# Two-layer graph attention on eight cores: where the second layer's weights are loaded, what fills TensorE's gaps, and how the last tiles are normalised

### Which function is being tuned?

```python
# layer 0: h = x, adjacency mask adj > 0
Wh_l = leaky_relu(h @ W_l, 0.2); Wh_r = leaky_relu(h @ W_r, 0.2)     # per head
e = Wh_l @ a + swapaxes(Wh_r @ a)                                    # [H, N, N]
att = softmax(where(adj > 0, e, -9e15), axis=-1)
x = layernorm(x + elu(att @ Wh_r))
# layer 1
h = einsum('bnf,hfo->bhno', x, W)
e = leaky_relu(s1[:, None] + s2[None, :], 0.2)                       # s1 = h@a1, s2 = h@a2
attn = softmax(where(adj > 0, e, -9e15), axis=-1)
x = layernorm(x + concat_heads(attn @ h))
```

### Which lines change?

- The four W_rows tiles get a place of their own, that of `at8` (the mask of the second graph in bytes, which GpSimd's `narrow` writes later). Their load is issued behind the last x tile and four row tiles instead of behind the sixth x tile. Their split into high and low parts moves from about 19 us to the end of the first layer, and `narrow` waits for it.
- The first two adjacency loads are issued ahead of three W_r splits instead of behind them, and the early lists of all engines have a new order.
- Fillers in `first0`: 3 and 8 transposes of the identity become 4 and 2 matmuls of 512 columns. Six transposes are new ahead of the second graph's first projection in the second layer.
- The maxima are spread with a broadcast column times the identity; the step that made a diagonal, its tile and the tile of ones are gone.
- The end: `moments1` (ACT's statistics of tiles 0 to 3 of the second graph) is gone, and VectorE's `stats1` does these four tiles. `finish1` is cut into `finish1` and `close1`. The last four tiles go in the order 6, 7, 4, 5, and VectorE normalises two of them (7 and 5) instead of one.

```diff
-        w1_raw = x_res[:, 0:KC, :]
+        w1_raw = w1_in[:, :, :]          # w1_in has the place of at8
     "sync": (
-        "load_w0 load_xt*2 load_w0*3 load_xt*3 load_w1 load_xt*11 load_rows*4 store_x1*3 ...
+        "load_w0 load_xt*2 load_w0*3 load_xt*14 load_rows*4 load_w1 store_x1*3 ...
     "scalar": (
-        "load_w0 split_x*2 load_w0*3 split_x*2 leaky*2 load_adj*2 split_x leaky split_w1 ...
+        "load_w0 split_x*2 load_adj*2 load_w0*3 split_x leaky split_x leaky split_x*2 load_adj ...
             def narrow(b, u):
+                if u == 0:
+                    pool.wait_ge(w1_ready, 1)
             def first0(_, __):
-                    keep_busy((3, 8)[n])
+                    keep_warm((4, 2)[n], ps_xt_flat)
+            def keep_warm(times, y):
+                for _ in range(times):
+                    pe.matmul(y, xT_hi[0][:, 0, :], w0_hi[:, 0, :], start=True, stop=True)
             def turn_top(n):
-                dve.wait_ge(top_one_ready, n + 1)
-                dve.tensor_scalar(top_diag[0:H, :], ident[0:H, 0:H], top_one[0:H, :], None, ALU.mult).then_inc(top_diag_ready, 1)
             def spread_top(n):
-                pe.wait_ge(top_diag_ready, n + 1)
-                pe.matmul(ps_top[n][:, P:P + H], ones_sq[:, :], top_diag[:, :], start=True, stop=True).then_inc(top_spread, 1)
+                pe.wait_ge(top_one_ready, n + 1)
+                pe.matmul(ps_top[n][:, P:P + H], top_one[:, :].broadcast_to([P, P]), ident[:, 0:H], start=True, stop=True).then_inc(top_spread, 1)
             def project1(b, j):
+                if m == T:
+                    pe.wait_ge(elu_ready, B * T)
+                    keep_busy(6, ps_four[:, 2, 0:P])
     "vector": (
-        ... "gates*5 total1 shift1 gates*4 total1 gated1*2 total1 finish1 most1 gated1 most1*2 gated1 total1 finish1 "
-        "shift1 rest1*3 most1 rest1 shift1*2 norm_last "),
+        ... "gates*3 stats1*2 gates total1 stats1*2 gates total1 gates*2 most1*2 gated1*2 shift1 finish1 close1 most1*2 "
+        "gated1 total1 gated1 shift1 finish1 total1 close1 rest1*4 shift1*2 norm_last*2 "),
-            def moments1(b, t):
-                act.wait_ge(res_ready, b * U + U - 4)
-                r, scratch = x_res[:, slot(b, t), :], rows_in[t % 2][:, :]
-                pair = mv_last[t // 2]
-                act.activation(scratch, r, ACT.Copy, scale=-1.0 / D, accum_out=pair[:, t % 2, 0:1]).then_inc(shift_ready, 1)
-                act.wait_ge(shift_ready, t + 1)
-                act.activation(scratch, r, ACT.Square, bias=pair[:, t % 2, 0:1], accum_out=pair[:, t % 2, 1:2]).then_inc(spread_ready, 1)
+            def rank(b, t):
+                return (B + b) * T + (TH + (t - TH + 2) % TH if b == B - 1 and t >= TH else t)
```

More of the change, by code:

```diff
@@ L22 @@
     "tensor": (
[13 rows of a table removed]
-    "scalar": (
-        "load_w0 split_x*2 load_w0*3 split_x*2 leaky*2 load_adj*2 split_x leaky split_w1 split_x*2 leaky*2 load_adj "
-        "split_x leaky load_adj split_x*2 load_adj*2 leaky*2 split_x load_adj split_x*2 spread_top0 load_adj weigh0 "
-        "leaky weigh0 load_adj leaky split_x*2 leaky weigh0 leaky weigh0 load_adj*2 split_x weigh0 leaky weigh0 leaky "
[2 rows of a table removed]
[13 rows of a table added]
+    "scalar": (
+        "load_w0 split_x*2 load_adj*2 load_w0*3 split_x leaky split_x leaky split_x*2 load_adj leaky*2 load_adj "
+        "split_x*3 load_adj leaky*2 load_adj leaky*2 split_x*3 load_adj*2 split_x spread_top0 leaky weigh0 split_x "
+        "load_adj leaky weigh0 split_x leaky weigh0 load_adj weigh0*2 load_adj leaky split_x leaky weigh0 load_adj*2 "
[2 rows of a table added]
         "elu*2 scores1 split_x1 scores1 norm0 split_x1 norm0 scores1 split_x1 norm0*2 scores1 split_x1 scores1*2 "
@@ L54 @@
         "divide1 all1 evict1*4 all1 split_xw evict1 divide1 all1 evict1*2 norm1 all1 weigh1 evict1 split_xw all1 "
[4 rows of a table removed]
[4 rows of a table added]
     "vector": (
[7 rows of a table removed]
+        "load_w0 split_x*2 load_w0*3 split_x*2 mask split_x mask score split_x*2 score*2 mask split_x*2 mask score*2 "
+        "split_x score split_x score*2 mask top0 mask split_x turn_top0 spread_top0 split_x mask weigh0 split_x mask "
+        "split_x weigh0*3 mask*2 score split_x divide0 mask weigh0*2 score mask score divide0*2 score*2 divide0*2 mask "
[4 rows of a table added]
         "shift0 divide0 low0*2 elu split_x1 elu low0 split_x1 low0 split_x1 elu*2 stats0*2 split_x1 stats0*2 shift0 "
@@ L113, in streams @@
         "load_residual": second,
-        "store1": tiles[:-2] + [(1, 7), (1, 6)],
+        "store1": tiles[:-4] + [(1, 6), (1, 7), (1, 4), (1, 5)],
         "leaky": tiles,
@@ L141, in streams @@
         "at_conv": second,
-        "norm1": [(0, 0), (0, 1), (0, 2), (0, 3), (0, 4), (0, 5), (0, 6), (0, 7), (1, 0), (1, 1), (1, 2), (1, 3), (1, 4), (1, 5), (1, 6)],
-        "moments1": [(1, 0), (1, 1), (1, 2), (1, 3)],
+        "norm1": [(0, 0), (0, 1), (0, 2), (0, 3), (0, 4), (0, 5), (0, 6), (0, 7), (1, 0), (1, 1), (1, 2), (1, 3), (1, 6), (1, 4)],
         "score": tiles,
@@ L157, in streams @@
         "total1": units,
-        "stats1": first,
+        "stats1": first + [(1, t) for t in range(TH)],
         "shift1": [(0, 0), (0, 1), (0, 2), (0, 3), (1, 0), (1, 1), (1, 2), (1, 3)],
@@ L161, in streams @@
         "finish1": [(1, 14), (1, 15)],
-        "most1": [(1, 4), (1, 5), (1, 6), (1, 7)],
-        "rest1": [(1, 4), (1, 5), (1, 6), (1, 7)],
-        "norm_last": [(1, 7)],
+        "close1": [(1, 14), (1, 15)],
+        "most1": [(1, 6), (1, 7), (1, 4), (1, 5)],
+        "rest1": [(1, 6), (1, 7), (1, 4), (1, 5)],
+        "norm_last": [(1, 7), (1, 5)],
         "first0": [(0, 0)],
@@ L199, in program @@
         at32 = sb("at32", [P, T, N], F32R)
+        with ExitStack() as shared:
+            w1_in = shared.enter_context(nc.sbuf_tensor("w1_in", [P, KC, D], F32))
         at8 = sb("at8", [P, T, N], U8)
@@ L216, in program @@
         top_in = sb("top_in", [P, P], F32)
-        top_diag = sb("top_diag", [P, H], F32)
         top_one = sb("top_one", [P, 1], F32)
-        ones_sq = sb("ones_sq", [P, P], F32)
         s_cols = sb("s_cols", [P, (T - 1) * SC + P], F32)
@@ L233, in program @@
         stats_last = sb("stats_last", [P, TH, 2, 6], F32)
-        mv_last = [sb(f"mv_last{i}", [P, 2, 2], F32) for i in range(2)]
         mhalf = sb("mhalf", [P, 2], F32)
@@ L326, in program @@
         top_one_ready = sem("top_one_ready")
-        top_diag_ready = sem("top_diag_ready")
         top_spread = sem("top_spread")
@@ L343, in program @@
         mv_ready = sem("mv_ready")
-        shift_ready = sem("shift_ready")
-        spread_ready = sem("spread_ready")
         most_ready = sem("most_ready")
@@ L430, in gated_sum @@
             return ps_o[M // 2 % 2][:, M % 2, :]
[L432 to L439, removed]
         def evictions(m):
@@ L512, in norm1 @@
             def norm1(b, t):
-                if b == B - 1 and t == T - 1:
-                    sp.wait_ge(last_normed, 1)
+                n = rank(b, t)
+                if b == B - 1 and t >= TH and t % 2:
+                    sp.wait_ge(last_normed, 1 if t == T - 1 else 2)
                 else:
-                    sp.wait_ge(normed, (B + b) * T + t + 1)
+                    sp.wait_ge(normed, n + 1 - (b == B - 1 and t == TH))
                 sp.dma_start(out[b].rearrange("(p t) f -> p t f", t=T)[:, t, :], x_res[:, slot(b, t), :]
@@ L534, in _ @@
             pool.memset(mhalf[:, :], -0.5).then_inc(const_ready, 1)
-            pool.memset(ones_sq[:, :], 1.0).then_inc(const_ready, 1)
             pool.memset(s_cols[:, :], 0.0).then_inc(const_ready, 1)
             pool.memset(top_in[:, :], 0.0).then_inc(const_ready, 1)
-            pool.memset(top_diag[:, :], 0.0).then_inc(const_ready, 1)
+            pool.memset(top_one[:, :], 0.0).then_inc(const_ready, 1)
             pool.wait_ge(w0_ready, KC)
@@ L545, in _ @@
                                    pattern=[[-1, H], [0, P]], channel_multiplier=1).then_inc(pick_raw_ready, 1)
-            pool.wait_ge(const_ready, 6)
+            pool.wait_ge(const_ready, 5)
             pool.wait_ge(a_loaded, 16)
@@ L580, in scale_of_norm @@
                 i = g % 3
-                pair = moments(g)
-                if pair in mv_last:
-                    pool.wait_ge(spread_ready, 2 * mv_last.index(pair) + 2)
-                    pool.tensor_scalar(pair[:, :, 1], pair[:, :, 1], 1.0 / D, EPS, ALU.mult, ALU.add).then_inc(var_ready, 1)
-                else:
-                    pool.wait_ge(mv_ready, counted(2 * g + 2))
-                    pool.tensor_scalar(pair[:, :, 1], pair[:, :, 1], EPS, 1.0, ALU.add, ALU.mult).then_inc(var_ready, 1)
+                pair = mv[i]
+                pool.wait_ge(mv_ready, 2 * g + 2)
+                pool.tensor_scalar(pair[:, :, 1], pair[:, :, 1], EPS, 1.0, ALU.add, ALU.mult).then_inc(var_ready, 1)
                 pool.wait_ge(var_ready, g + 1)
@@ L739, in norm1 @@
```

(39 more changed lines are left out.)

### What did one profiled run look like?

How to read it: one execution, slowest core, us unless ns; L and a number is a source line. 1 busy time by engine, 2 the same in 40 slices (tenths; PEclk the granted TensorE clock), 3 DMA queues, 4 the chain that set the end, 5 groups by cost and what they waited for, 6 DMA issues and landing times.

```text
span 380.6 us, 7829 instructions; the slowest of 8 cores (378.0 to 380.6 us)
## 1 busy us (share of the span) xinstructions
PE 363.2 (95%) x2775; PEld 350.0 (92%) x2775; DVE 319.7 (84%) x594; ACT 257.9 (68%) x716; POOL 297.6 (78%) x283
## 2 busy tenths in 40 slices
PE   7998999999999998999999999999999999999980
PEld 5787779999999998999999999999999999999980
DVE  2376778997878786699999998999999999998974
ACT  4353452259355563663678789699999888978994
POOL 1525478587677997989699799998999999988772
PEclk9999999999999999999999999999999999999997
DMA  8879745526386445230000000000000520000005
GB/s 202 232 227 228 237 150 167 126 98 220 127 198 219 151 142 164 83 84 0 3 3 2 0 2 0 3 3 0 3 2 28 143 54 29 29 28 29 1 29 193
DMA packets 16454, 34.61 MB, mean 91 GB/s; under 512 B 1952, under 2 KB 1952, under 8 KB 16416
## 3 DMA queue, kind: packets, MB, share of 16 engines
q1 hardware_dynamic: 14112, 25.73, 22.3%
q10 hardware_dynamic: 2304, 8.39, 8.0%
HBM read 25.72 MB, written 8.39 MB: 90 GB/s over the span
## 4 chain that ended last, share of the span: by engine, by line
PE 77%; DVE 12%; DMA 5%; issue 2%; ACT 2%; POOL 1%; ACTq 0%; SPq 0%; DVEq 0%; POOLq 0%
PE ps_four L1279 14%; PE ps_pair L1255 14%; PE ps_y L1279 13%; PE ps_y L1182 9%; DVE gate L1031 7%; PE ps_pair L1182 4%; DMA hh<-adjT 4%; PE ps_four L1155 2%; PE ps_y L1206 2%; PE ps_y L1213 2%; PE ps_y L1212 2%; PE ps_y L1214 2%; PE ps_y L1207 2%; PE ps_y L1208 2%; PE ps_four L1157 2%; PE ps_four L1156 2%
## 5 line engine op out<-in xcount | busy, mean ns | idle before, releaser
L1031 DVE SCALAR_TENSOR_TENSOR gate<-ps_four,fac,at 128x512 fp32r<-128x512 f32 x256 | 171.6, 741 | 6.4 <-PE ps_y L1279 6.0
L1255 PE MATMUL ps_pair<-xs,at 128*128 128x260 f32 x512 | 73.6, 286 | 0.0
L1279 PE MATMUL ps_four<-xs,gate 128*128 128x260 f32 x512 | 68.5, 283 | 0.2 <-DVE gate L1031 0.2
L1255 PEld LDWEIGHTS ps_pair<-xs,at 128*128 128x128 f32 x512 | 67.0, 188 | 0.7
L1279 PE MATMUL ps_y<-xs,gate 128*128 128x260 f32 x496 | 67.5, 282 | 0.0
L1279 PEld LDWEIGHTS ps_four<-xs,gate 128*128 128x128 f32 x512 | 64.6, 188 | 0.6 <-DVE gate L1031 0.5
L1279 PEld LDWEIGHTS ps_y<-xs,gate 128*128 128x128 f32 x496 | 63.8, 188 | 0.6
L819 ACT ACTIVATE ax<-ps_pair,fac 128x130 f32<-128x130 f32 x128 | 40.5, 374 | 18.2 <-PE ps_pair L1255 17.7
L646 POOL TENSOR_TENSOR ev<-ev,ax 128x520 f32<-128x520 f32 (+1 forms) x32 | 37.9, 1185 | 7.6 <-ACT ax L819 3.3
L629 POOL TENSOR_TENSOR xs<-xw,xs 128x1040 fp32r<-128x1040 f32 x16 | 36.0, 2249 | 3.7 <-ACT xs L804 3.7
L643 POOL TENSOR_TENSOR ev<-ev 128x520 f32<-128x520 f32 (+1 forms) x32 | 35.0, 1093 | 0.9 <-ACT ev L842 0.9
(11 more groups left out here) (159 smaller groups left out, 846.9 us busy)
## 6 DMA issues: line engine op xcount, KB each, us to landing
hh<-adjT ACTq DMA_DIRECT2D x16, 512.0 KB, 5.0
x_res<-x_scratch SPq DMA_DIRECT2D x24, 256.0 KB, 4.1
hh<-xT SPq DMA_DIRECT2D x16, 256.0 KB, 6.0
x_res<-x SPq DMA_DIRECT2D x16, 256.0 KB, 3.1
x_scratch<-x_res SPq DMA_DIRECT2D x16, 256.0 KB, 2.5
out<-x_res SPq DMA_DIRECT2D x16, 256.0 KB, 2.5
x_res<-W_r SPq DMA_DIRECT2D x4, 256.0 KB, 6.1
x_res<-W_rows SPq DMA_DIRECT2D x4, 256.0 KB, 6.6
```

What stands on the lines that cost most here:

```text
L1031: ins = dve.scalar_tensor_tensor(out=gate[m % 2][:, u, :], in0=ps_b[m % 2], scalar=fac[b][:, 0, u, h:h + 1], in1=at32[:, u, half * NH:(hal ...
L1255: mm = pe.matmul(ps_ax[:, 0:4 * C], at32[:, u, c * P:(c + 1) * P], xs[:, s:s + 2, u, 2:4, :].rearrange("p s a c -> p s (a c)"), start=(u = ...
L1279: mm = pe.matmul(gated_sum(M)[:, 0:4 * C], gate[m % 2][:, u, i * P:(i + 1) * P], xs[:, (b * H + h) % Q, u, :, :].rearrange("p a c -> p (a ...
```

### How long did it take before?

| what | us |
|---|---|
| time, median of 3 (lowest to highest) | 386.67 (386.0 to 388.1) |
| time of the profiled execution | 382.76 |
| span of the profiled core 6 (all cores 378.0 to 380.6) | 380.6 |
| PE busy, share of the span | 363.2, 95% |
| DVE busy | 319.7, 84% |
| ACT busy, POOL busy | 257.9, 297.6 |
| mean busy share of the DMA engines, 0 to 40 us | 0.81 to 0.87 |

### Faster or slower?

Run time stayed within half a per cent, up by 0.26%.

| kernel, and the runs of before that it is compared with | median us | ratio to before (95% interval) |
|---|---|---|
| after, first chip, 12 runs (before 386.5) | 387.44 | 1.0026 (1.0013 to 1.0038) |
| after, run again on another chip, 8 runs (before 384.05) | 386.22 | 1.0055 (1.0036 to 1.0074) |

The change made the kernel slower by 0.3 to 0.55%. The medians take in all executions; the ratios leave out some of over 398 us, in which a die of the chip was disturbed. The profiled execution of before that stands above was a quick one (382.76 us, where the twelve runs beside the kernel after had a median of 386.5), so its distance to the profile after, 387.35 us, overstates the change.

The account below looks back on a forecast made before the run. TensorE was taken to bound the kernel, busy for 363.2 of 380.6 us with unchanged work. The terms 0.5 + 1.0 + 0.3 + 1.0 - 0.4 gave 2.4 us saved, so 384.3 us, range 382.0 to 387.0.

Parts of the forecast that it names:

- With 1 MB out of the early transfers the adjacency tiles land sooner and the stalls go: 1.0 us.: Early first layer: moving 1 MB of weights later lands adjacency tiles sooner, removing most of 0.98 us and smaller stalls, about 1.0 us.
- 0.98 us stall: Near the start, TensorE stood 0.98 us for a split that sat behind a mask and its adjacency load.
- Two matmuls instead of eight transposes: 0.5 us.: Start of TensorE: two 512-column matmuls at about 0.23 us each replace eight transposes (1.03 us), saving about 0.5 us.
- The diagonal step and the warmer clock: 0.3 us.: The diagonal step and a warmer clock before the second graph's projection are worth about 0.3 us together.
- The end: 1.0 us.: After the last matmul: sharing norms with VectorE and moving a 0.51 us statistic ahead saves about 1.0 us.
- The four statistics on VectorE cost 0.4 us.: VectorE takes four tiles' statistics, an estimated 3 us, in a stretch where it is nearly full; 0.4 us reaches TensorE.
- feared loss of over 3 us: Late gated sums: statistics wait in VectorE's fixed list, the last gates come over 3 us later and TensorE waits for them.
- 388.7 us: Time forecast for the strongest slower case, in which late gates on VectorE eat the whole gain.

### Why was the prediction wrong?

I forecast 384.3 us, 2.4 us below before, with a range to 387.0. It came out at 387.44 us, 0.26% above before, and at 0.55% above on a second chip. The main cause is in the first layer, where TensorE is the limit and I had booked a gain: from the third x tile's projection to the second layer's first one the kernel after took 106.59 us against 105.05, 1.5 of the 2.3 us that the mean core lost on the second chip. By an estimate from two chips about half of that is matmuls that read W_r's two parts (the tile w0) from a worse address; with w0 put back to a multiple of 128 bytes the stretch took 105.88 us. The other half is the new order of the early lists, which puts one wait of 1.1 us on every core. The next largest loss, on the way into the second layer, was 0.5 us there and up to 2 us in other traces; its cause is open.

- **"With 1 MB out of the early transfers the adjacency tiles land sooner and the stalls go: 1.0 us."** This is the step that failed. The 0.98 us stall that I priced stood on the slowest core of one trace. In the mean of the eight cores the wait at this x tile was 0.2 us, and all waits for split x tiles in the stretch were 0.5 to 0.6 us, so there was no microsecond to win. With the late weights alone in the kernel before, the wait did go (0.02 us in the mean), so its direction was right, but the time was 384.00 us against 384.05. And the new lists made a wait of 1.1 us in the same place, on all eight cores of the second chip. I read the change as a shift of DMA traffic and took its lists for a detail.
- **The address, not foreseen.** The prediction had no term for it. The change deletes three kinds of small tiles, and everything allocated behind them moves by 608 bytes. The 512-column projections came every 0.234 us instead of 0.227, 1.1 to 1.2 us over 168 of them, of which the longer wait takes a part back when the address is repaired. The kernel before with only 32 bytes put in showed the same, 396 ns a matmul instead of 389.
- **"Two matmuls instead of eight transposes: 0.5 us."** The filler itself is shorter, 0.63 us in the profile instead of 1.03. What it gave the kernel is not shown: from before to after the start of the third x tile's projection moved by 0.1 us, and with the old fillers put back it came 0.5 us later in the mean, in a trace whose cores differ by 2.8 us there.
- **"The diagonal step and the warmer clock: 0.3 us."** Of the right size: the waits around the maxima went from 0.9 us to 0.7 on core 0 of the second chip. With 32 bytes put into the kernel before, three cores waited 1.7 us or more there and their clock then fell to 1.2 GHz; in such executions the step is worth more, and I had not seen that in the one trace.
- **"The end: 1.0 us."** The mechanism was right and most of its gain was given back. From the end of the last matmul to the end of the last norm every core took 7.0 us in the kernel before and 6.1 in the kernel after. But from there to the end of the span the mean of the cores went from 4.0 to 4.7 us. Two tiles now finish at the same time, and their two stores of 256 KB stand last together; that this is why was not tested. The whole tail, from the start of the last gated sum, shrank by 0.2 us.
- **"The four statistics on VectorE cost 0.4 us."** Measured 0.5 us: the gated sums took 194.93 us against 194.43, and 194.26 with the old end. The windows of the kernel after (core 0, second chip) show it:

```profile
350.00:360.00 10.00, 9.89 (x79) 9.60 (x79) 9.99 (x18) 7.67 (x27) 6.06 (x7) 1.00 0.11 42
```

  In the kernel before, VectorE was busy for 9.17 us of this window and ScalarE for 9.94. Now VectorE is full (9.99), ScalarE is at 7.67, and TensorE, which had no idle time in this window, has 0.11 us. The feared loss of over 3 us did not come. The new list of TensorE keeps more `all1` sums, which need no gates, for the end; that they filled the gaps is likely but was not tested. The 388.7 us that I gave for that loss don't follow from my own terms either: 3 us in place of 0.4 make 386.9.
- **The way into the second layer.** The prediction had no term for this either. On the second chip the stretch from the second layer's first projection to the first gated sum grew by 0.5 us in the mean and by 2.7 us on the worst core, where TensorE waited 1.9 us for the second graph's tiles to come back from HBM. Elsewhere it grew more. The kernel after took 56.1 us on the first chip against 54.7. On a third chip it was 56.8 us with only the early part of the change and 54.7 with the old lists. All four traces with the old early lists have 54.7 to 54.9 us, all seven with the new ones 55.3 to 56.8. So it comes with the early part, and on the slowest core it can cost more than the first layer's loss. That the late split of the weights did it was my theory, and it fell: with the late weights alone the stretch was 54.70 us, and with the early split 55.49. The fillers are not it either (55.6 us with the old ones put back). The kernel before has a wait of that size too, but rarely (1.7 us on one core of one trace). Whether the lists or the new maxima make it more frequent stays open.
- **The clock.** On the first chip the kernel after ran at a granted clock of 0.81 of full speed twice, for about 15 us on all cores of one die and for less on the other. All twelve executions there list a low mean clock on the four cores of one die (0.973 to 0.985, where the one listed execution of the kernel before has 0.988 to 0.991), and in the traced one that die's median core took 385.2 us against 382.6 for the other, so there the falls set the slowest core. The same kernel on the second chip had 1.00 in these stretches, and was slower against before all the same (0.55%). The Trainium skill, page "TensorE: Matmul & The Clock Gate", section "Seeing it yourself", tells of a peak-current limit that takes a whole die to 13/16 of the clock once three of its cores run dense matmuls. The level agrees (13/16 is 0.8125, the windows show 0.81 and 0.82), and so does that a whole die is hit. That it comes with the load does not: all eight cores ran dense matmuls in every trace, ten of the eleven traces of this study showed none of it, and it ended by itself with TensorE still full. Whether the kernel before has such falls on the first chip, and so how much of the 0.26% measured there is the clock, stays open: its one trace has none, but may be from another moment.

### What carries over to other kernels?

A stall on the slowest core of one trace is not a stall of the kernel: look at the same wait on all cores before it is booked as a gain. When an in-order list is reordered, each entry that can wait (here a load whose buffer must come free) holds up all behind it, and the few list entries can matter more than the transfer the change is named for. When a change deletes or adds a small tile, look at where the large operands behind it start; one unused tile puts them back.

### What did the runs show of the hardware?

- A 512-column fp32r matmul's duration went with the start address of its moving operand w0, though its two other operands stayed where they were: 389 ns at a multiple of 128 bytes (the kernel before, the same with the late weights, and the kernel after with 96 bytes added), 394 ns at 64 beside one, 396 ns at 96 beside, 396 to 397 ns at 32 beside. In start-to-start time it was 0.227 us against 0.233 to 0.234 at the three other starts. The Trainium skill, page "SBUF — State Buffer", section "Operand start alignment", asks for a start at a multiple of the element size; the starts here all comply, and the speeds differ. The shift moves the tiles behind w0 too, but these matmuls don't read them, and the 260-column gated sums of the second layer, whose tiles moved by the same 32 bytes, took 194.35 us against 194.43. The starts are counted with each tile padded to 32 bytes.
- Clock: behind a wait of 1.7 us the granted clock of one core was 0.57 in the mean of 4 us, so mostly 1.2 GHz; behind a wait as long in the kernel before, in another trace, it stayed at 1.00. A third level, 0.81 of full speed, was seen in the trace of one chip alone.
